# Operand copies in pairs of parts, the bound spilled ahead of them, and inverse square roots on VectorE

## The chip, the cores and the metric

The kernel runs on one core of one Trainium2 chip. The metric is the time of one execution on the device in microseconds (us); a kernel's time is the median of several executions. PE is TensorE, DVE is VectorE, ACT is ScalarE, POOL is GpSimd, and SP is the engine whose queue issues nearly all of the DMA transfers here (SPq in the rows).

## The reference

Signals `x` (8 batches, 64 channels, 128 steps, 64 variables) and 77 text tokens a batch become 8 sequences of 64 x 16 + 77 = 1101 rows of 64 features. One block of layers follows, each with a residual:

```python
h = tokens(x, W)                       # patches of 16 steps, rfft, linear
h = concat([h, text_tree(x_txt, ...)]) # a tree of 7 nodes a token, normed at each level
h = h + s4_layer(layernorm(h), ...)    # long convolution by FFT, gelu, linear, gelu, norm
h = h + ffn(layernorm(h), ...)

def ffn(x):                            # nh = ne = 4, d = 16
    sx = einsum('bsh,ndh->bnsd', x, hl_w) + hl_b
    q = einsum('bnsd,neod->bneso', sx, wq)      # 4 experts a head
    k, v = ...                                  # one a head
    scores = einsum('bnesd,bntd->bnest', q, k) * d ** 0.5 + causal
    qkv = einsum('bnest,bntd->bnesd', softmax(scores), v)
    gs = softmax(gate_w of all four experts' outputs)
    hn = layernorm(sum over e of qkv * gs + resid)
    hx = fc2(relu(fc1(hn))) + hn
    fout = layernorm(hx)                        # per head, 16 features
    return fout * softmax(fout @ fgate_w.T)
```

## The kernel before

There are three stages. The front stage (to about 415 us) makes the tokens, the text tree and the taps of the long convolution, and loads the weights on SP. The scan stage (to about 677 us) norms all rows (L744 and `norm_rows`) and does the convolution and its linear part. The attention stage takes the rest.

Of the loads at the head of the front stage, those of the token weights (L231, two) have 18 rows of many short pieces, those of `x` (L255) 64 rows.

In the attention stage a batch's 1101 rows are padded to LP = 1152, nine tiles of 128. The stage runs in periods p = -1 to 8, written out per engine by the position s = 0 to 91 (SPAN = NH x NU = 4 heads x 23 units). In a period PE interleaves the scores and sums of batch p, the projections of batch p+1 (the prologue, `pro`) and the norm, fc1, fc2 and gate of batch p-1 (the epilogue, `prev`). PE follows its written order; DVE, POOL and SP each work their queues in order. PE hands results over in two PSUM banks, which DVE empties (`free`), so PE waits when DVE is late. POOL sets the causal masks on the exponentials (L1844) and takes the square roots (L1825) at given s.

Scores are bf16 products of split numbers: Q and K each exist as three bf16 parts (t = 0, 1, 2), and six products of parts (`TERMS_Q`, `TERMS_K`) are summed by stacking 6 x 16 rows on the contraction side, with one further row for a bound that is taken off before the exponential. DVE writes the parts to `qs` and `ks`. SP spills them to DRAM (`qk_parts_b`, L1610 to L1615), waits for the landing (L1617), and copies them back for each head to the operand tiles `qop` and `kop` (L1625, L1626): 12 copies, one for each term and side, each to 16 partitions. A Q copy has its source as 16 rows of four pieces of LP, for the rows of a head lie in DRAM in the order of expert, then feature. For head 0 SP then waits for the bound's tile `mt` (L1628), spills it (L1630), and waits for that (L1632). One copy per head brings the bound row (L1633). PE waits for the 13 copies of a head before its first score. Then SP issues the head's four mask loads (`mk`, L1642), after the fourth head the stores of a finished batch (L1647), and in the next period's code the load of the batch's rows `hb` (L1600) and of `hr` (L1605).

Roots: DVE computes a variance (L1983, L2100), POOL raises it to -0.5 (`root`, L1825), and DVE scales by it. `FXNORM` is the norm after the experts are mixed (variance at s = 11, POOL's two halves at s = 18 and 20, scaling L2061 at 23), `XNORM` the norm of `hb` (L2066 on, s = 29, 31, 35), `LASTNORM` the one after fc2 (s = 43; 51 and 53; 57), and `RNORM` one in period 0 alone. POOL waits for the variance in order, among its masks.

Of the kernel before, what the change touches and what calls it, by code (L numbers as in the profile page):

```python
# [8 lines left out]
I32 = mybir.dt.int32  # L9
# [5 lines left out]
P = 128  # L15
B, C, T, V = 8, 64, 128, 64
D = 64
# [24 lines left out]
def rows(ap, n):  # L42

    return bass.AP(ap.tensor, ap.offset, [[0, n], *[list(x) for x in ap.ap]])

# [69 lines left out]
def stage_front(nc, t, w, h1d, krev_d):  # L115
# [5 lines left out]
    with ExitStack() as ctx:  # L121
# [105 lines left out]
        with nc.Block() as block:  # L227
            @block.sync
            def _(sp):
# [49 lines left out]
                for n in range(NH):  # L279
                    r = slice(HD * n, HD * n + HD)  # L280
                    o = HD * n
                    sp.dma_start(w.wbd[r, D * n:D * n + D], t["L0_ffn_wq"][n].rearrange("e o d -> d (e o)"), allow_slow_non_contiguous=True).then_inc(weights, 16)
                    sp.dma_start(w.wbd[r, 256 + o:272 + o], t["L0_ffn_wk"][n].rearrange("o d -> d o"), allow_slow_non_contiguous=True).then_inc(weights, 16)
                    sp.dma_start(w.wbd[r, 320 + o:336 + o], t["L0_ffn_wv"][n].rearrange("o d -> d o"), allow_slow_non_contiguous=True).then_inc(weights, 16)
# [5 lines left out]
                sp.dma_start(w.blkq[:], t["c_blkq"]).then_inc(weights, 16)  # L290
# [29 lines left out]
                sp.wait_ge(weights, 16 * 82)  # L320
# [293 lines left out]
def stage_ssm(nc, t, w, h1d, krev_d, h2d):  # L614
# [4 lines left out]
    with ExitStack() as ctx:  # L619
# [21 lines left out]
        s_h, dve, pv, pr = sem("h_loaded"), sem("u_steps"), sem("u_var"), sem("u_rstd")  # L641
# [11 lines left out]
        with nc.Block() as block:  # L653
# [85 lines left out]
            @block.gpsimd  # L739
            def _(pool):  # L740
                pool.memset(mh[:], -0.5).then_inc(mh_ok, 1)
                pool.wait_ge(mh_ok, 1)
                pool.wait_ge(pv, 1)
                pool.tensor_tensor(stat[:, 3], stat[:, 2], mh[:], ALU.pow).then_inc(pr, 1)  # L744
                with pool.Fori(0, D // (2 * HC)) as it:
                    pool.wait_ge(lv, it + 1)
                    pool.sem_inc(side, 1)
                    pool.tensor_tensor(stl[:, 3], stl[:, 2], mh[:, 0:NA], ALU.pow).then_inc(lr, 1)

                def root(q):  # L750
# [12 lines left out]
                finish(1)  # L763
                root(3)
                finish(2)

            @block.vector
            def _(v):
# [10 lines left out]
                for n in range(NH):  # L779
# [12 lines left out]
                norm_rows(nc, v, ch, pv, pr, 1, ut[:, :, 2:2 + NA, :].rearrange("p d a b -> p a b d"),  # L792
                          hh[:], sq[:], stat, NG, cut=B)
                ch.wait()
# [58 lines left out]
TERMS_Q = (0, 1, 0, 2, 0, 1)  # L853
TERMS_K = (0, 0, 1, 0, 2, 1)
# [581 lines left out]
def stage_ffn_bounded(nc, w, h2d, out, flag_d):  # L1436
# [13 lines left out]
    mt_d = nc.dram_tensor("bound_part", (B, HE, LP), BF16).ap()  # L1450
    xsrc = lambda b: h2d[b].rearrange("(a p) d -> p a d", p=P)
    with ExitStack() as ctx:
# [12 lines left out]
        mh = sb("b_mh", [P, 4 * NA])  # L1465
# [39 lines left out]
                 "variance", "rstd", "parts_ready", "mask_ready", "bound_ready", "values_put", "scored", "exped", "masked", "summed",  # L1505
                 "sums_copied", "logits", "logits_exped", "gate_logits", "gate_exped", "result", "stored", "spilled", "passed",
                 "pool_passed", "sp_passed", "mh_ready", "xn_ready", "fx_ready",
                 "flag_ready", "bad_ready", "flag_done", "const_ready")
        (late_ok, rn_ok, r_load, h_load, hr_load, full, free, dve, var, rstd, parts, mask_ok, bound_ok, vput, scored, exped, masked,
         summed, acc_free, logit, logit_exp, glogit, gate_exp, result, stored, spilled, passed, pool_passed, sp_passed,  # L1510
         mh_ok, xn_ok, fx_ok, flag_ready, bad_ready, flag_ok, const_ok) = (sem("b_" + n) for n in names)
# [53 lines left out]
        def norms_before(p):  # L1565
            if isinstance(p, int) and p <= 0:
                return 1 + p
            return p * 5 - 2 if isinstance(p, int) and p == B else p * 5 - 1

# [16 lines left out]
        with nc.Block() as block:  # L1586
            @block.sync
            def _(sp):
# [5 lines left out]
                def run(p, att, pro, prev):  # L1594
# [11 lines left out]
                    if pro:  # L1606
# [9 lines left out]
                        sp.wait_ge(spilled, c * 64 + 64)  # L1616
                        sp.sem_inc(sp_passed, 1)  # L1617
                        for n in range(NH):
                            if att:

                                sp.wait_ge(scored, p * NUB + (n + 1) * NU)
                                sp.sem_inc(sp_passed, 1)
                            for i, (qp, kp) in enumerate(zip(TERMS_Q, TERMS_K)):
                                r = slice(HD * i, HD * i + HD)
                                sp.dma_start(qop[r, n], qk[qp, D * n:D * n + D].rearrange("(e o) q -> o e q", o=HD)).then_inc(placed[n], 16)  # L1625
                                sp.dma_start(kop[r, n], qk[kp, 2 * P + HD * n:2 * P + HD * n + HD]).then_inc(placed[n], 16)  # L1626
                            if n == 0:
                                sp.wait_ge(bound_ok, c + 1)  # L1628
                                sp.sem_inc(sp_passed, 1)
                                sp.dma_start(mt_, mt[:]).then_inc(spilled, 16)  # L1630
                                sp.wait_ge(spilled, c * 64 + 80)
                                sp.sem_inc(sp_passed, 1)  # L1632
                            sp.dma_start(qop[KT:KT + 1, n], rows(mt_[NE * n:NE * n + NE], 1)).then_inc(placed[n], 16)  # L1633

                            sp.wait_ge(mask_ok, 3 * c + 3)
                            sp.sem_inc(sp_passed, 1)
                            if att:
                                sp.wait_ge(acc_free, p * 3 * NH + 3 * n + 5)
                            else:
# [16 lines left out]
            def _(pe):  # L1656
# [21 lines left out]
                def scores(p, u):  # L1678

                    n, un = divmod(u, NU)  # L1680
                    if un == 0:
                        pe.wait_ge(placed[n], (p + 1) * (13 * 16))
# [135 lines left out]
            def _(pool):  # L1818
                pool.memset(mh[:], -0.5).then_inc(mh_ok, 1)
                pool.wait_ge(mh_ok, 1)  # L1820

                def root(c, st, lo, hi):

                    pool.wait_ge(var, c)
                    pool.tensor_tensor(st[:, 3, lo:hi], st[:, 2, lo:hi], mh[:, lo:hi], ALU.pow).then_inc(rstd, 1)  # L1825

# [20 lines left out]
                def run(p, att, pro, prev):  # L1847
                    norms = 0
                    for s in range(SPAN):
                        if att:  # L1850
                            mask(p, s)
                        for when, st, n, on_ in ((FXNORM, stat, NA * NH, prev), (RNORM, stat, NA * NH, att and not prev), (XNORM, statx, NA, pro), (LASTNORM, stat, NA * NH, prev)):
                            if on_ and s in when[1]:
                                i, m = when[1].index(s), n // len(when[1])
                                norms += i == 0
                                root(variances(p) + norms, st, i * m, (i + 1) * m)
                    if not att and not prev:
                        pool.wait_ge(rstd, 1)
# [9 lines left out]

                def variances(p):
                    if isinstance(p, int) and p <= 0:  # L1870
                        return 1 + p
                    return p * 3 - 1 if isinstance(p, int) and p == B else p * 3
# [6 lines left out]
            def _(v):  # L1879
# [17 lines left out]
                FULL_STEPS = 88  # L1897
# [6 lines left out]
                def empty(p, base, kind, c):  # L1904
# [33 lines left out]
                    elif kind == "feat":  # L1938
# [4 lines left out]
                        if i == 0:  # L1943

                            v.wait_ge(spilled, (p + 1) * 64 + 16)
# [33 lines left out]
                def centred_variance(src, sq, st, n, d, eps):  # L1979
# [3 lines left out]
                    ts(st[:, 2, 0:n], st[:, 0, 0:n], 1.0 / d, eps, ALU.mult, ALU.add).then_inc(var, 1)  # L1983
# [30 lines left out]
                def run(p, att, pro, prev):  # L2014
                    k[0], first[0] = 0, parity(p)
                    base = jobs_before(p)
                    roots0 = norms_before(p)
                    at = jobs(att, pro, prev)
                    for s in range(SPAN):
# [31 lines left out]
                        if att and not prev and s == RNORM[0] + 3:  # L2051
                            ch.step(red(stat[:, 0], tmp[:], AX.X, ALU.add))
                            ts(stat[:, 2], stat[:, 0], 1.0 / D, EPS, ALU.mult, ALU.add).then_inc(var, 1)
                        if att and not prev and s == RNORM[2]:
                            v.wait_ge(rstd, roots0 + 2)
# [3 lines left out]
                        if prev and s == FXNORM[2]:  # L2059
                            v.wait_ge(rstd, roots0 + 2)  # L2060
# [9 lines left out]
                        if pro and s == XNORM[2]:  # L2070
                            v.wait_ge(rstd, roots0 + 2 * att + 1)
# [24 lines left out]
                        if s == LASTNORM[0]:  # L2096
# [3 lines left out]
                            ts(stat[:, 2], stat[:, 0], 1.0 / HD, FEPS, ALU.mult, ALU.add).then_inc(var, 1)  # L2100
                        if s == LASTNORM[2]:
                            v.wait_ge(rstd, roots0 + 4 + pro)
# [48 lines left out]
def consts():  # L2151
# [13 lines left out]
    for e in range(NE):  # L2165
# [3 lines left out]
        "c_blkq": (heads[:, None, None] + 8 * np.arange(2)[None, :, None]) == np.arange(16),  # L2169
        "c_blkk": (np.arange(D) // 16)[:, None] == np.arange(16) // 4,  # L2170
# [36 lines left out]
```

## Time and profile before

| | |
|---|---|
| median of 3 runs (lowest to highest) | 2010.24 us (1994.3 to 2013.34) |
| the profiled execution | 2007.25 us |
| its span | 2005.5 us |
| TensorE's mean granted clock over the span | 0.781 of full |
| busy in the span: PE, DVE, ACT, POOL | 73%, 44%, 36%, 28% |
| periods 1 to 5 | 154 to 156.5 us each |

A busy share over the whole span mixes stages with different limits, so the waits are read by place: which wait ends last in front of an instruction. A wait is put down to the semaphore that came last. In windows, a DMA share of 1 means that all 16 DMA engines are busy; packets may overlap, so it can pass 1.

### The profile page before, as it was taken

To read this page: it belongs to the slowest core of one execution; us is meant where nothing else is said; L and a number is where in the kernel's file an instruction comes from. 1 tells how busy PE (TensorE), PEld (TensorE's weight loads), DVE (VectorE), ACT (ScalarE), POOL (GpSimd) and SP (SyncE) were. 2 spreads that over 40 slices of the span, in tenths; PEclk is the share of its full clock that TensorE was granted. 3 is DMA by queue.
4 is the path that set the end of the run, shared out by engine and by line. 5 is a ranking of instruction groups with operands and counts; after the bars stand their busy time and mean duration, and the time that the engine had idled before them with its cause. 6 is when DMAs were issued, how large, how long until landed. Compare 5 with 4: busy or idle time off the path is not lost.

```text
span 2005.5 us, 33558 instructions
## 1 busy us (share of the span) xinstructions
PE 1468.9 (73%) x11700; PEld 720.9 (36%) x11700; DVE 887.6 (44%) x1698; ACT 727.6 (36%) x841; POOL 564.4 (28%) x756
## 2 busy tenths in 40 slices
PE   5731454206999139988989988988998998998963
PEld 5310232106995114433433433433333433433321
DVE  1000145554225583545554464473473473473343
ACT  0000000000123005656456456455456456456640
POOL 3677100102102503223313223223223123233331
PEclk9855677557995558979778788788788788888985
DMA  6500671094850226034026026026017017017000
GB/s 109 99 15 16 115 171 15 0 235 166 301 193 12 65 67 86 10 82 70 10 64 94 7 63 98 1 63 103 1 50 116 1 39 114 14 45 114 1 13 6
DMA packets 147147, 142.69 MB, mean 71 GB/s; under 512 B 85096, under 2 KB 112272, under 8 KB 146974
## 3 DMA queue, kind: packets, MB, share of 16 engines
q1 hardware_dynamic: 127934, 133.51, 31.6%
q10 hardware_dynamic: 14720, 4.87, 1.1%
q0 software_dynamic: 4352, 2.43, 0.8%
q8 instruction: 89, 1.46, 0.4%
q14 instruction: 52, 0.43, 0.1%
HBM read 110.57 MB, written 25.44 MB: 68 GB/s over the span
## 4 chain that ended last, share of the span: by engine, by line
PE 36%; DVE 12%; DMA 5%; issue 5%; POOL 4%; SPq 2%; ACT 2%; DVEq 0%; POOLq 0%; ACTq 0%
PE b_pso L1714 11%; PE b_pss L1690 11%; POOL b_stat L1825 3%; PE b_psm L1741 3%; PE b_psm L1758 2%; DMA qk_parts_b<-b_qs 2%; ACT b_pb L1806 2%; PE b_psm L1770 2%; DMA bound_part<-b_mt 2%; PE b_psm L1753 2%; PE b_psm L1673 1%; PE b_psm L1750 1%; DVE b_rq L1948 1%; PE b_psm L1775 1%; DVE b_qs L1946 1%
## 5 line engine op out<-in xcount | busy, mean ns | idle before, releaser
L1806 ACT ACTIVATE b_pb<-b_pss 128x1024 f32<-128x1024 f32 (+2 forms) x736 | 668.2, 937 | 588.4 <-PE b_pss L1690 454.4
L1844 POOL TENSOR_SCALAR_AFFINE_SELECT b_pb<-b_pb 128x256 f32<-128x256 f32 (+1 forms) x544 | 234.4, 449 | 847.9 <-ACT b_pb L1806 841.2
L1714 PE MATMUL b_pso<-b_pb,b_vop 128*32 128x77 f32 (+4 forms) x5376 | 411.1, 420 | 28.2 <-POOL b_pb L1844 26.9
L1690 PE MATMUL b_pss<-b_qop,b_kop 97*128 97x512 bf16 (+3 forms) x1536 | 380.0, 367 | 54.5 <-DMA b_qop<-bound_part 32.6
L1690 PEld LDWEIGHTS b_pss<-b_qop,b_kop 97*128 97x128 bf16 x1536 | 128.5, 108 | 289.6 <-ACT b_pb L1806 135.0
L1714 PEld LDWEIGHTS b_pso<-b_pb,b_vop 128*32 128x32 f32 x5376 | 122.2, 120 | 231.9 <-issue 143.7
L695 PE MATMUL psc<-tz,ub 128*32 128x128 f32 x2304 | 128.7, 278 | 46.0 <-DVE ub L805 46.0
L695 PEld LDWEIGHTS psc<-tz,ub 128*32 128x32 f32 x2304 | 127.6, 110 | 46.8 <-issue 46.1
L2029 DVE TENSOR_TENSOR b_ofm<-b_pso,b_mk 128x512 f32<-128x512 f32 (+1 forms) x96 | 51.8, 539 | 194.8 <-PE b_pso L1714 192.3
L355 PE MATMUL psy<-stream,g 128*128 128x512 f32 x128 | 80.9, 758 | 59.6 <-issue 51.9
L1825 POOL TENSOR_TENSOR b_stat<-b_stat,b_mh 128x18 f32<-128x18 f32 x34 | 109.0, 3225 | 38.8 <-DVE b_stat L2100 27.3
L1741 PEld LDWEIGHTS b_psm<-w_mixer,b_ofm 128*128 128x128 f32 (+1 forms) x576 | 80.1, 212 | 97.0 <-issue 76.0
L1741 PE MATMUL b_psm<-w_mixer,b_ofm 128*128 128x84 f32 (+1 forms) x576 | 96.7, 311 | 23.1 <-DVE b_ofm L2029 23.1
L1911 DVE COPY b_ot<-b_psm 128x336 f32<-128x336 f32 (+1 forms) x96 | 40.1, 418 | 150.8 <-PE b_psm L1741 150.0
L412 ACT COPY y<-psy 64x512 f32<-64x512 f32 x16 | 9.3, 579 | 204.1 <-remote 148.8
L1758 PE MATMUL b_psm<-b_xt,w_all 65*128 65x384 f32 (+1 forms) x144 | 77.3, 631 | 0.8 <-DVE b_rq L1948 0.3
L355 PEld LDWEIGHTS psy<-stream,g 128*128 128x128 f32 x128 | 29.5, 236 | 106.9 <-issue 104.6
L1688 PE MATMUL b_pss<-b_qop,b_kop 97*128 97x308 bf16 x288 | 65.8, 312 | 0.0
L730 ACT COPY yc<-psc 96x512 f32 x16 | 16.9, 1058 | 132.2 <-PE psc L695 132.2
L362 PE MATMUL pst<-fold,y 128*128 128x64 f32 x128 | 18.4, 311 | 61.6 <-issue 42.7
L452 POOL TENSOR_TENSOR st<-st,mhalf 77x32 f32<-77x32 f32 (+2 forms) x3 | 10.0, 3334 | 176.2 <-DVE st L468 176.2
L449 POOL DMA_INDIRECT go<-to_d,opi x56 | 54.4, 971 | 17.1 <-issue 17.1
(320 smaller groups left out, 1592.5 us busy)
## 6 DMA issues: line engine op xcount, KB each, us to landing
tz<-taps SPq DMA_DIRECT2D x64, 576.0 KB, 4.8
b_qop<-qk_parts_b SPq DMA_DIRECT2D x192, 144.0 KB
stream<-in_x SPq DMA_DIRECT2D x16, 1024.0 KB
qk_parts_b<-b_qs SPq DMA_DIRECT2D x16, 864.0 KB, 5.3
b_kop<-qk_parts_b SPq DMA_DIRECT2D x192, 36.0 KB
b_mk<-b_mskf SPq DMA_DIRECT2D x128, 36.0 KB, 3.8
qk_parts_b<-b_ks SPq DMA_DIRECT2D x8, 432.0 KB, 4.1
h<-h ACTq DMA_DIRECT2D x9, 256.0 KB, 4.1
```

What stands on the lines that cost most here:

```text
L355: mm = pe.matmul(psy[:, k, j, :], g[:, r], x[:, k, 8 * j:8 * j + 8, r * V:(r + 1) * V], start=(r == 0), stop=(r == KB - 1))
L449: pool.indirect_dma_start(go[:, b, j, :], None, to_d, bass.IndirectOffsetOnAxis(ap=opi[:, b, j:j + 1], axis=0)).then_inc(s_gath, 16)
L695: mm = pe.matmul(psc[32 * i:32 * i + 32, g, c, :], ub[:, g, c, o:o + 32], tz[:, k, LP - P - P * dl:LP - P * dl], start=(dl == 0), stop=(dl ...
L1688: mm = pe.matmul(pss[:, u % 2, b, 0:NE * w], lhs, qop[:, n, :, q0:q0 + w], start=True, stop=True, skip_group_check=True)
L1690: mm = pe.matmul(pss[:, u % 2, b, col:col + w], lhs, qop[:, n, e, q0:q0 + w], start=True, stop=True, skip_group_check=True)
L1714: mm = pe.matmul(pso[VW * ee:VW * (ee + 1), (3 * n + x) % 2, q0 - QT * x:q0 - QT * x + w], vop[0:r, j, n, :], pb[0:r, slot_, b, cc:cc + w] ...
L1741: mm = pe.matmul(bank()[0:wd, (a - c[0]) * MIXW:(a - c[0] + 1) * MIXW], ofm[:, (3 * n + x) % 2, (a - c[0]) * P:(a - c[0]) * P + wd], mixer ...
L1758: mm = pe.matmul(bank()[0:m, 0:FB], wall[:, g * P:g * P + m], xt[:, x * FB:(x + 1) * FB], start=True, stop=True)
L1806: nc.scalar.activation(pb[:, s % PB, 0:nb, 0:w], pss[:, s % 2, 0:nb, 0:w], ACT.Exp, scale=float(HD) ** 0.5).then_inc(exped, 1)
L1825: pool.tensor_tensor(st[:, 3, lo:hi], st[:, 2, lo:hi], mh[:, lo:hi], ALU.pow).then_inc(rstd, 1)
L1844: ins = pool.affine_select(out=v_, in_=v_, compare_op=ALU.is_ge, fill=0.0, base=0, pattern=pat, channel_multiplier=-1)
L2029: tt(ofm[:, (3 * n + x) % 2, 0:w], pso[:, (3 * n + x) % 2, 0:w], mk[:, n, QT * x:QT * x + w], ALU.mult).then_inc(acc_free, 1)
```

## The change

Q's weights are loaded so that the rows of a head lie in DRAM in the order of feature, then expert (16 loads for 4, and another table for the sums of squares by head). The copies to the operand tiles are made for two terms at a time: the source has the two parts outermost, then 16 rows, then one run (four pieces of LP for Q, one for K), and the destination is 32 partitions; the terms are put in another order so that each pair is two parts at a fixed distance. SP spills the bound's tile, with a semaphore of its own, after the spills of Q and before it waits for them. All roots of the attention stage and the root at the head of the scan stage are made on DVE by `inverse_root`: an integer first guess and three Newton steps, 12 instructions in a chain, right behind the variance. POOL keeps the masks and some work beside the scan.

```diff
+MAGIC = float(0x5F3759DF)
+
+def inverse_root(nc, ch, out, x, tmp):
+    v, o, i = nc.vector, out.bitcast(I32), x.bitcast(I32)
+    ch.step(v.tensor_scalar(o, i, 1, None, ALU.logical_shift_right))
+    ch.step(v.tensor_scalar(o, o, -1.0, MAGIC, ALU.mult, ALU.add))
+    for scale in (1.0, -2.0, 16.0):
+        ch.step(v.tensor_tensor(tmp, x, out, ALU.mult))
+        ch.step(v.tensor_tensor(tmp, tmp, out, ALU.mult))
+        if scale != 16.0:
+            ch.step(v.scalar_tensor_tensor(out, tmp, -3.0 * scale * scale, out, ALU.add, ALU.mult))
+    ch.step(v.tensor_scalar(tmp, tmp, -0.5 / 4096.0, 1.5 / 16.0, ALU.mult, ALU.add))
+    ch.step(v.tensor_tensor(out, out, tmp, ALU.mult))
...
-                    sp.dma_start(w.wbd[r, D * n:D * n + D], t["L0_ffn_wq"][n].rearrange("e o d -> d (e o)"), allow_slow_non_contiguous=True).then_inc(weights, 16)
+                    for e in range(NE):
+                        sp.dma_start(w.wbd[r, D * n:D * n + D].rearrange("d (o e) -> d o e", e=NE)[:, :, e], t["L0_ffn_wq"][n, e].rearrange("o d -> d o"), allow_slow_non_contiguous=True).then_inc(weights, 16)
...
-                sp.dma_start(w.blkq[:], t["c_blkq"]).then_inc(weights, 16)
+                sp.dma_start(w.blkq[:], t["c_blkqo"]).then_inc(weights, 16)
...
-                pool.wait_ge(pv, 1)
-                pool.tensor_tensor(stat[:, 3], stat[:, 2], mh[:], ALU.pow).then_inc(pr, 1)
...
-                norm_rows(nc, v, ch, pv, pr, 1, ut[:, :, 2:2 + NA, :].rearrange("p d a b -> p a b d"),
-                          hh[:], sq[:], stat, NG, cut=B)
-                ch.wait()
...
+                ch.step(ts(stat[:, 2], stat[:, 0], 1.0 / D, EPS, ALU.mult, ALU.add))
+                inverse_root(nc, ch, stat[:, 3], stat[:, 2], stat[:, 1])
...
-TERMS_Q = (0, 1, 0, 2, 0, 1)
-TERMS_K = (0, 0, 1, 0, 2, 1)
+TERMS_Q = (0, 1, 0, 0, 1, 2)
+TERMS_K = (0, 1, 1, 2, 0, 0)
...
+    pair_of = lambda x, parts, row, dims: bass.AP(x.tensor, x.offset + (parts[0] * (2 * P + D) + row) * LP, [[(parts[1] - parts[0]) * (2 * P + D) * LP, 2], *dims])
...
-                        sp.wait_ge(spilled, c * 64 + 64)
+                        sp.wait_ge(bound_ok, c + 1)
+                        sp.sem_inc(sp_passed, 1)
+                        sp.dma_start(mt_, mt[:]).then_inc(bound_spilled, 16)
+                        sp.wait_ge(spilled, c * 48 + 64)
                         sp.sem_inc(sp_passed, 1)
                         for n in range(NH):
...
-                            for i, (qp, kp) in enumerate(zip(TERMS_Q, TERMS_K)):
-                                r = slice(HD * i, HD * i + HD)
-                                sp.dma_start(qop[r, n], qk[qp, D * n:D * n + D].rearrange("(e o) q -> o e q", o=HD)).then_inc(placed[n], 16)
-                                sp.dma_start(kop[r, n], qk[kp, 2 * P + HD * n:2 * P + HD * n + HD]).then_inc(placed[n], 16)
+                            for i in range(0, len(TERMS_Q), 2):
+                                r = slice(HD * i, HD * i + 2 * HD)
+                                sp.dma_start(qop[r, n], pair_of(qk, TERMS_Q[i:i + 2], D * n, [[NE * LP, HD], [1, NE * LP]])).then_inc(placed[n], 16)
+                                sp.dma_start(kop[r, n], pair_of(qk, TERMS_K[i:i + 2], 2 * P + HD * n, [[LP, HD], [1, LP]])).then_inc(placed[n], 16)
                             if n == 0:
-                                sp.wait_ge(bound_ok, c + 1)
-                                sp.sem_inc(sp_passed, 1)
-                                sp.dma_start(mt_, mt[:]).then_inc(spilled, 16)
-                                sp.wait_ge(spilled, c * 64 + 80)
+                                sp.wait_ge(bound_spilled, c * 16 + 16)
                                 sp.sem_inc(sp_passed, 1)
...
-                        pe.wait_ge(placed[n], (p + 1) * (13 * 16))
+                        pe.wait_ge(placed[n], (p + 1) * (7 * 16))
...
-                def root(c, st, lo, hi):
-
-                    pool.wait_ge(var, c)
-                    pool.tensor_tensor(st[:, 3, lo:hi], st[:, 2, lo:hi], mh[:, lo:hi], ALU.pow).then_inc(rstd, 1)
-
...
-                FULL_STEPS = 88
+                FULL_STEPS = 127
...
-                    ts(st[:, 2, 0:n], st[:, 0, 0:n], 1.0 / d, eps, ALU.mult, ALU.add).then_inc(var, 1)
+                    ch.step(ts(st[:, 2, 0:n], st[:, 0, 0:n], 1.0 / d, eps, ALU.mult, ALU.add))
+                    inverse_root(nc, ch, st[:, 3, 0:n], st[:, 2, 0:n], st[:, 1, 0:n])
...
                         if prev and s == FXNORM[2]:
-                            v.wait_ge(rstd, roots0 + 2)
                             tt(fx[:], mix[:], bcast(stat[:, 3], HD), ALU.mult).then_inc(fx_ok, 1)
...
-                            ts(stat[:, 2], stat[:, 0], 1.0 / HD, FEPS, ALU.mult, ALU.add).then_inc(var, 1)
+                            ch.step(ts(stat[:, 2], stat[:, 0], 1.0 / HD, FEPS, ALU.mult, ALU.add))
+                            inverse_root(nc, ch, stat[:, 3], stat[:, 2], stat[:, 1])
                         if s == LASTNORM[2]:
-                            v.wait_ge(rstd, roots0 + 4 + pro)
```

## Rows read from the trace of the kernel before

**Rows 1.** Busy time of each engine in period 1, from the windows by period.
```profile
core 0: us, PE busy (x) PEld busy (x) DVE busy (x) ACT busy (x) POOL busy (x), PEclk, DMA share, GB/s
893.50:1049.30 155.80, 140.15 (x1071) 56.70 (x1071) 80.82 (x172) 84.08 (x95) 44.05 (x73) 0.83 0.30 52
```

**Rows 2.** Waits by engine and releaser: us in total, times, longest us.
```profile
PE b_pss L1690 <- DMA b_qop<-bound_part: 32.6, 7, 6.3
PE b_pss L1690 <- issue: 18.9, 1, 18.9
DVE b_fx L2061 <- POOL b_stat L1825: 25.7, 8, 6.5
SPq L318 <- DVE kr L575: 13.9, 1, 13.9
```

**Rows 3.** Timeline from period 1 to 2: start, us, operation [idle before <-releaser].
```profile
1032.59 0.75 DVE L2088 TENSOR_SCALAR b_mt<-b_bound 16x1152 bf16<-16x1152 f32 x1
1035.39 0.37 SPq L1625 DMA_DIRECT2D b_qop<-qk_parts_b  x1
1041.99 0.34 SPq L1630 DMA_DIRECT2D bound_part<-b_mt  x1
1047.54 0.24 SPq L1633 DMA_DIRECT2D b_qop<-bound_part  x1
1049.33 1.03 PE L1690 MATMUL b_pss<-b_qop,b_kop 97*128 97x512 bf16 x2 [4.68 <-DMA b_qop<-bound_part]
1082.42 0.42 SPq L1600 DMA_DIRECT2D b_hb<-h  x1
```

**Rows 4.** Windows: spills, operand copies, the token weights' load, loads of x.
```profile
1031.00:1033.00 2.00, 1.94 (x13) 0.37 (x12) 1.91 (x3) 1.97 (x3) 0.00 (x0) 1.00 1.01 386
1041.00:1043.00 2.00, 1.90 (x34) 0.83 (x34) 0.69 (x1) 1.23 (x3) 0.47 (x2) 1.00 1.10 138
3.50:6.00 2.50, 0.00 (x0) 0.00 (x0) 0.00 (x0) 0.00 (x0) 0.00 (x0) 1.00 0.79 87
20.00:36.00 16.00, 11.79 (x56) 12.13 (x57) 0.00 (x0) 0.00 (x0) 8.83 (x10) 1.00 1.14 195
```

**Rows 5.** DMA issues: count, KB each, median us from issue to landing.
```profile
b_qop<-qk_parts_b SPq DMA_DIRECT2D x192, 144.0 KB
b_kop<-qk_parts_b SPq DMA_DIRECT2D x192, 36.0 KB
b_hb<-h SPq DMA_DIRECT2D x8, 288.0 KB, 3.3
```

**Rows 6.** Timeline of period 2 around the norm of hb and the last norm.
```profile
1092.70 0.74 DVE L2066 TENSOR_REDUCE b_statx<-b_hb 128x9 f32<-128x576 f32 x1
1098.45 0.86 PE L1770 MATMUL b_psm<-b_fxt,w_fcw 65*64 65x384 f32 x2 [0.17 <-DVE b_ot L1911]
1122.87 0.51 DVE L1911 COPY b_ot<-b_psm 128x336 f32<-128x336 f32 x1 [1.15 <-PE b_psm L1741]
1123.43 0.69 PE L1750 MATMUL b_psm<-w_all,b_xt 65*128 65x64 f32 x2 [0.34 <-DVE b_ot L1911]
```

**Rows 7.** Timeline of period 2 around Pool's first roots, and one window behind them.
```profile
1073.85 6.40 POOL L1825 TENSOR_TENSOR b_stat<-b_stat,b_mh 128x18 f32<-128x18 f32 x2
1074.69 0.69 DVE L2029 TENSOR_TENSOR b_ofm<-b_pso,b_mk 128x512 f32<-128x512 f32 x1 [5.14 <-PE b_pso L1714]
1080.76 0.48 PE L1714 MATMUL b_pso<-b_pb,b_vop 77*32 77x77 f32 x8 [1.99 <-POOL b_pb L1844]
1081.00:1085.00 4.00, 3.70 (x24) 2.29 (x16) 2.02 (x4) 1.02 (x1) 1.28 (x3) 0.50 0.68 160
```

**Rows 8.** Timeline: two small VectorE steps, one behind the other.
```profile
1033.86 0.20 DVE L2114 TENSOR_TENSOR b_gs<-b_gs,b_mx 128x36 f32<-128x36 f32 x1
1034.09 0.20 DVE L2115 TENSOR_TENSOR b_stat<-b_stat,b_gs 128x36 f32<-128x36 f32 x1
```

**Rows 9.** Timeline: VectorE behind Pool's root before the scan, and in the tail.
```profile
458.47 7.90 DVE L611 TENSOR_TENSOR ut<-hh,stat 128x4608 f32<-128x4608 f32 x1 [12.08 <-POOL stat L744]
1990.37 0.31 DVE L2105 TENSOR_TENSOR b_tmp<-b_fo,b_stat 128x144 f32<-128x144 f32 x1 [6.51 <-POOL b_stat L1825]
```

More of the change, by code:

```diff
@@ L319, in _ @@
                 sp.wait_ge(kr_stored, 16)
-                sp.wait_ge(weights, 16 * 82)
+                sp.wait_ge(weights, 16 * 94)
             @block.tensor
@@ L640, in stage_ssm @@
         psw = ps("f_psw", [P, 512])
-        s_h, dve, pv, pr = sem("h_loaded"), sem("u_steps"), sem("u_var"), sem("u_rstd")
+        s_h, dve = sem("h_loaded"), sem("u_steps")
         s_tz = [sem(f"taps{k}_loaded") for k in range(2 * HC)]
@@ L791, in _ @@
                 v.wait_ge(s_h, 16 * B)
-                norm_rows(nc, v, ch, pv, pr, 1, ut[:, :, 2:2 + NA, :].rearrange("p d a b -> p a b d"),
-                          hh[:], sq[:], stat, NG, cut=B)
-                ch.wait()
+                ch.step(red(stat[:, 0], hh[:], AX.X, ALU.add))
+                ch.step(ts(stat[:, 1], stat[:, 0], -1.0 / D, None, ALU.mult))
+                ch.step(tt(hh[:], hh[:], bcast(stat[:, 1], D), ALU.add))
+                ch.step(tt(sq[:], hh[:], hh[:], ALU.mult))
+                ch.step(red(stat[:, 0], sq[:], AX.X, ALU.add))
+                ch.step(ts(stat[:, 2], stat[:, 0], 1.0 / D, EPS, ALU.mult, ALU.add))
+                inverse_root(nc, ch, stat[:, 3], stat[:, 2], stat[:, 1])
+                ch.step(tt(ut[:, :, 2:2 + NA, :].rearrange("p d a b -> p a b d"), hh[:].rearrange("p (a b) d -> p a b d", b=B),
+                           bcast(stat[:, 3].rearrange("p (a b) -> p a b", b=B), D), ALU.mult))
                 v.wait_ge(s_hl, 16 * B)
@@ L1464, in stage_ffn_bounded @@
         statx = sb("b_statx", [P, 4, NA])
-        mh = sb("b_mh", [P, 4 * NA])
         xt = sb("b_xt", [D + 1, LP])
@@ L1504, in stage_ffn_bounded @@
         names = ("late_ready", "resid_normed", "resid_loaded", "h_loaded", "h_again", "bank_full", "bank_free", "vector_steps",
-                 "variance", "rstd", "parts_ready", "mask_ready", "bound_ready", "values_put", "scored", "exped", "masked", "summed",
-                 "sums_copied", "logits", "logits_exped", "gate_logits", "gate_exped", "result", "stored", "spilled", "passed",
-                 "pool_passed", "sp_passed", "mh_ready", "xn_ready", "fx_ready",
+                 "parts_ready", "mask_ready", "bound_ready", "values_put", "scored", "exped", "masked", "summed",
+                 "sums_copied", "logits", "logits_exped", "gate_logits", "gate_exped", "result", "stored", "spilled", "bound_spilled", "passed",
+                 "pool_passed", "sp_passed", "xn_ready", "fx_ready",
                  "flag_ready", "bad_ready", "flag_done", "const_ready")
-        (late_ok, rn_ok, r_load, h_load, hr_load, full, free, dve, var, rstd, parts, mask_ok, bound_ok, vput, scored, exped, masked,
-         summed, acc_free, logit, logit_exp, glogit, gate_exp, result, stored, spilled, passed, pool_passed, sp_passed,
-         mh_ok, xn_ok, fx_ok, flag_ready, bad_ready, flag_ok, const_ok) = (sem("b_" + n) for n in names)
+        (late_ok, rn_ok, r_load, h_load, hr_load, full, free, dve, parts, mask_ok, bound_ok, vput, scored, exped, masked,
+         summed, acc_free, logit, logit_exp, glogit, gate_exp, result, stored, spilled, bound_spilled, passed, pool_passed, sp_passed,
+         xn_ok, fx_ok, flag_ready, bad_ready, flag_ok, const_ok) = (sem("b_" + n) for n in names)
         placed = [sem(f"b_head{n}_placed") for n in range(NH)]
@@ L1563, in parity @@
             return jobs_before(p if isinstance(p, int) else 1) % 2
[L1565 to L1568, printed above, removed]
         def periods(eng, run):
@@ L1818, in _ @@
             def _(pool):
-                pool.memset(mh[:], -0.5).then_inc(mh_ok, 1)
-                pool.wait_ge(mh_ok, 1)
-                def root(c, st, lo, hi):
-                    pool.wait_ge(var, c)
-                    pool.tensor_tensor(st[:, 3, lo:hi], st[:, 2, lo:hi], mh[:, lo:hi], ALU.pow).then_inc(rstd, 1)
                 def mask(p, u):
@@ L1847, in run @@
                 def run(p, att, pro, prev):
-                    norms = 0
                     for s in range(SPAN):
@@ L1851, in run @@
                             mask(p, s)
[L1852 to L1856, printed above, removed]
                     if not att and not prev:
-                        pool.wait_ge(rstd, 1)
                         pool.memset(kop[KT:KB_], -1.0).then_inc(late_ok, 1)
@@ L1867, in run @@
                         pool.memset(ot[:], 1.0).then_inc(late_ok, 1)
[L1869 to L1872, printed above, removed]
                 periods(pool, run)
@@ L1943, in empty @@
                         if i == 0:
-                            v.wait_ge(spilled, (p + 1) * 64 + 16)
+                            v.wait_ge(spilled, (p + 1) * 48 + 16)
                         ch.step(cp(dst(0), bank()[0:m, 0:FB]))
@@ L2016, in run @@
                     base = jobs_before(p)
-                    roots0 = norms_before(p)
                     at = jobs(att, pro, prev)
@@ L2052, in run @@
                             ch.step(red(stat[:, 0], tmp[:], AX.X, ALU.add))
-                            ts(stat[:, 2], stat[:, 0], 1.0 / D, EPS, ALU.mult, ALU.add).then_inc(var, 1)
+                            ch.step(ts(stat[:, 2], stat[:, 0], 1.0 / D, EPS, ALU.mult, ALU.add))
+                            inverse_root(nc, ch, stat[:, 3], stat[:, 2], stat[:, 1])
                         if att and not prev and s == RNORM[2]:
-                            v.wait_ge(rstd, roots0 + 2)
                             tt(h4[:], h4[:], bcast(stat[:, 3], D), ALU.mult).then_inc(rn_ok, 1)
@@ L2059, in run @@
                         if prev and s == FXNORM[2]:
-                            v.wait_ge(rstd, roots0 + 2)
                             tt(fx[:], mix[:], bcast(stat[:, 3], HD), ALU.mult).then_inc(fx_ok, 1)
@@ L2070, in run @@
                         if pro and s == XNORM[2]:
-                            v.wait_ge(rstd, roots0 + 2 * att + 1)
                             tt(xn[:], hb[:], bcast(statx[:, 3], D), ALU.mult).then_inc(xn_ok, 1)
@@ L2099, in run @@
                             ch.step(red(stat[:, 0], t64.rearrange("p a n d -> p (a n) d"), AX.X, ALU.add))
-                            ts(stat[:, 2], stat[:, 0], 1.0 / HD, FEPS, ALU.mult, ALU.add).then_inc(var, 1)
+                            ch.step(ts(stat[:, 2], stat[:, 0], 1.0 / HD, FEPS, ALU.mult, ALU.add))
+                            inverse_root(nc, ch, stat[:, 3], stat[:, 2], stat[:, 1])
                         if s == LASTNORM[2]:
-                            v.wait_ge(rstd, roots0 + 4 + pro)
                             r3 = st4(3)
@@ L2169, in consts @@
         "c_blkq": (heads[:, None, None] + 8 * np.arange(2)[None, :, None]) == np.arange(16),
+        "c_blkqo": (4 * (np.arange(P) // 64) + np.arange(P) % 4)[:, None, None] + 8 * np.arange(2)[None, :, None] == np.arange(16),
         "c_blkk": (np.arange(D) // 16)[:, None] == np.arange(16) // 4,
```

## The prediction

> **What bounds the kernel now.** I read the windows by period first. In a steady period of the attention stage PE is busy 140.15 of 155.8 us, VectorE 80.82, Pool 44.05 and the DMA engines 0.30 of their time [rows 1]: PE sets the pace, and a change is worth what it takes from, or adds to, the waits in which PE stands. The waits name those that the diff touches [rows 2]: 32.6 us in seven starts of a period, where the scores wait for the bound row of head 0 (4.7 each; before period 0 the same wait is booked as issue, 18.9), and 25.7 us in which VectorE waits for Pool's root, 6.5 of them once. Then the timeline around one start [rows 3]: once the spills of Q have landed, the first operand copy is issued at 1035.39, the bound's spill only behind all twelve copies at 1041.99, the bound row at 1047.54, and the first score runs at 1049.33. Heads 1 to 3 follow, and the next batch's rows (hb) are asked for at 1082.42.
>
> **What the copies cost.** Of DMA windows I read the share beside the rate [rows 4]. The spills run at 386 GB/s with a share of 1.01, 24.1 GB/s per engine. The operand copies have a share of 1.10 too but move 138 GB/s: all sixteen engines work, crowded on the 16 partitions that one copy writes. A head has 6 x 144 + 6 x 36 KB = 1080 KB, 1.106 MB [rows 5], so about 8.0 us. The change moves the same bytes in six copies; the slowest count of the source becomes 2 (the two parts), of the destination 32 partitions, where both were 16. How many engines serve such a copy no row of before shows. The ends: sixteen engines at the spills' rate, 1.106 MB / 386 = 2.9 us a head; two engines, one for each part, 1.106 / (386 x 2/16 = 48.3) = 22.9 us; and two engines at the pace that one keeps in today's copies (138/16 = 8.6 GB/s), 64 us. The nearest row is the load of the token weights, whose slowest count is 18: alone on the queues it has a share of 0.79 where the loads of x, with a slowest count of 64, reach 1.14 [rows 4]. So work is not spread over all sixteen whatever the shape: 18 rows would be enough for each engine to have one, and yet engines seem to be left out. I take two engines, and the middle price: two writers on separate sets of 16 partitions don't crowd as sixteen do on one. 22.9 us a head, 91.6 for four.
>
> The Trainium skill, "DMA: Bandwidth & Descriptors", in "Why a DMA increments its semaphore by 16 and not by 1" and again under "Rules for kernel authors", states this outright: a transfer uses the largest number of engines up to 16 that divides the slowest count above 1 of both sides, so an outermost count of 2 confines it to two. By that rule the sum is the one below, 2293, and with sixteen engines the first rival's, 1930; the token weights' share agrees in direction, and no row of before shows a count of 2.
>
> **What that does, in the order of the timeline** [rows 3].
> (a) The start. The spills land as before (first copy 1035.39). With the bound's spill sent ahead of the copies (its tile is done at 1032.59 + 0.75, before the copies start, so SP's new wait holds nothing up; queued behind that wait are only the copies, which wait for the spills anyhow, and the bound's landing, 5.55 us from 1041.99 to 1047.54 now, runs beside the copies), the bound costs nothing more, but the head is there at 1035.4 + 22.9, and PE starts 1.8 after the last copy as now (1047.54 to 1049.33): 1060.1 instead of 1049.3, +10.8. Eight starts: +86.
> (b) The queue behind it. The other three heads are issued without a wait on the transfers, and hb on the same queue behind them. The last head lands at 1035.4 + 91.6 = 1127.0, and hb, whose rows go over all engines, has its share behind it on the two: 1127.0 + 3.3 [rows 5] = 1130.3. VectorE reads hb at 1092.70 today [rows 6], without a wait; by the later start and step (c) that becomes 1092.7 + 10.8 - 4.5 = 1099.0. VectorE works in order, so it stands 31 us, and behind it stand the evictions that PE's two banks need: at 1098.45 PE already waits for one of these [rows 6]. With a little slack, 30 us; seven loads of hb lie behind a batch's copies (periods 0 to 6): +210. After such a stand PE runs at half clock, as the 0.50 in 1081 to 1085 after a much shorter one [rows 7]: +2 each, +14. Head 1 lands at 1081 and is wanted some 37 us after the start, at 1097: free. The bank of masks and the stores ride behind the copies and have half a period.
> (c) The first norm of the attention's output. Pool's two halves take 6.40 us from 1073.85, behind its masks, and the mask that PE wants comes after them: PE waits 1.99 us at 1080.76, and then has half clock in 1081 to 1085 [rows 7]. On VectorE the root follows the variance (done at 1074.69 - 5.14 = 1069.55), where it now idles [rows 7]: 12 chained steps of 0.23 us (0.20 each, started 0.23 apart, at 128x36 [rows 8]; I take the same for 128x72, its cost per step being mostly fixed at these sizes) = 2.8 us. All of Pool's stall goes: 2.0 and, for 3.70 us of work at half clock and a little after it, 2.5, together 4.5, in 7 periods: -31.
> (d) The last norm: VectorE's next eviction starts at 1122.87, 1.15 after the variance, with PE waiting for it at 1123.43 [rows 6]. 2.8 us of steps there make PE 1.6 late: 7 x 1.6 = +11. The norm of hb: 2.8 us ahead of an eviction that PE waits for: between 0 and 2.8, I take 1.7, +12.
> (e) Before the scan VectorE waits 12.08 us for Pool's 11.89 [rows 9], and PE waits for VectorE: 12.1 - 2.8 = -9.3. In the tail nothing hides either root (6.5 us in rows 2, 6.51 in rows 9): 2 x (6.5 - 2.8) = -7.4. Period 0's root and that before it cancel.
> (f) Twelve more weight loads on SP, at some 0.5 us each as for a copy's issue, fall in the front stage ahead of SP's wait of 13.9 us for the taps [rows 2]: nothing; without that cover, +6.
>
> The profiled execution is 2007.25 us, 1.75 beyond its span of 2005.5 and 3 under the median. 2007 + 86 + 210 + 14 - 31 + 23 - 9 - 7 = 2293; I predict 2290.
>
> **Rivals.**
> 1. The six copies spread over all engines: faster. Into 32 partitions they are no slower than now. The head lands by 1044, before PE is done with the last batch, so the start's 4.7 us goes seven times (-33), 6.5 before period 0, some 2 of clock each (-14); with (c) to (e) -24, it gives 2007 - 78 = 1930, or 1935 where the copies keep today's 8.0 us. For it: the destination has 32 partitions, twice today's. Against it: the weights' share.
> 2. Two engines, but only late: hb gets its turn among the copies instead of behind them, or the engines take 33 GB/s each so that four heads are done before hb is wanted. This decides at (1099.0 - 3.3 - 1035.4) / 4 = 15 us a head, 73 GB/s. Then only (a) stays of the loss: 2007 + 86 - 24 = 2070. Against it: the spills show an engine at 24.1 GB/s with its share full [rows 4].
> 3. Four to eight engines: 11.5 us a head or less; the start is about where it is, hb not late, and the roots give 2007 - 24 = 1983, up to 2010 if VectorE's 39 further steps a period (9 us) cost PE more than (d).
> 4. Two engines at today's 8.6 GB/s: 256 us for four heads, more than a period: the copies set the pace, about 2800.
>
> **How the numbers follow.** Forecast 0.65, its own range 2190 to 2420: the low end has no loss of clock and 18 us of standing for hb, the high end 26 us a head (+3 on eight starts, +12 on seven stands, with the clock after them). Rivals: 0.17, 0.11, 0.04, 0.03. The sign hangs on one question, the number of engines. A range of 1980 to 2420 takes in rivals 2 and 3 and leaves rivals 1 and 4 out, 0.20. About one per cent is what a measurement here can tell from no change. Slower by over 1%: 0.65 + 0.11 + 0.03, less 0.01 for a start that is late only in part, 0.78; within 1%: that and half of rival 3, 0.03; faster: the other half and rival 1, 0.19.
>
> **What the changed profile would show.** Right: DMA share near 0.13 of sixteen engines during the copies at about 48 GB/s, first scores of a period waiting over 10 us for the bound row of head 0, a wait of VectorE's first hb line on the load of about 30 us, masks without roots between them, no wait of VectorE for Pool, 2.8 us from variance to scaling. Wrong: a share above 0.5 in the copies, starts without a wait (rival 1), hb there when wanted (rival 2). If the starts are late and PE has no stand around hb, (b) failed; if PE waits at the last norm more than 1.6 us, (d).

## The result and the profile after

| | before | changed |
|---|---|---|
| median (10 runs each) | 2007.25 us | 2298.67 us |
| lowest to highest | 1994.3 to 2016.81 | 2292.0 to 2305.38 |
| span of the profiled execution | 2005.5 us | 2292.5 us |
| mean granted TensorE clock | 0.781 | 0.745 |

The changed kernel is slower: its time is 1.1459 of the kernel's before, 95% interval 1.1426 to 1.1493.

Period 2 in the windows (from head 0's copies to the next batch's; length, then busy time of PE, PEld, DVE, ACT, POOL, clock, DMA share, GB/s):

```profile
1104.00:1302.00 198.00, 141.40 (x1072) 55.18 (x1071) 88.09 (x209) 83.86 (x96) 29.79 (x68) 0.76 0.13 43
```

PE has the work that it had [rows 1], 141.40 us to 140.15, in 198.0 us instead of 155.8. The period grew by 42 us and nearly all of it is standing. The waits (us in total, times, longest) answer to [rows 2]:

```profile
PE b_pss L1709 <- DMA b_qop<-bound_part: 110.9, 7, 16.6
PE b_pss L1709 <- issue: 31.0, 1, 31.0
DVE b_statx L2064 <- DMA b_hb<-h: 199.4, 8, 30.1
PE b_psm L1789 <- DVE b_ot L1910: 189.5, 7, 33.2
PE b_psm L1769 <- DVE b_ot L1910: 14.4, 6, 2.7
PE b_pso L1733 <- POOL b_pb L1855: 13.1, 40, 1.4
SPq L338 <- DVE kr L595: 9.7, 1, 9.7
```

The seven starts wait 15.8 us each for head 0, where they waited 4.7, and the one before period 0 31.0 where it was 18.9. The large new one is VectorE's wait for `hb`, 199.4 us in eight; the first of these (5.1) stands before period 0 and was there before. PE's wait of 189.5 us for an eviction behind it is the same stand, seen from PE. The wait of VectorE for Pool's root has gone from the list. The DMA windows around the start of period 1 (905: spills; the others: copies), answering to [rows 4], and the size of a copy:

```profile
905.00:907.00 2.00, 2.00 (x13) 0.37 (x11) 1.90 (x4) 1.80 (x2) 0.00 (x0) 1.00 1.02 385
924.00:926.00 2.00, 0.00 (x0) 0.00 (x0) 0.00 (x0) 0.00 (x0) 0.00 (x0) 0.50 0.13 50
930.00:932.00 2.00, 0.00 (x0) 0.00 (x0) 0.00 (x0) 0.00 (x0) 0.00 (x0) 0.50 0.12 46
...
b_qop<-qk_parts_b SPq DMA_DIRECT2D x96, 288.0 KB
```

2/16 is 0.125: the copies have two engines at work, at 46 to 50 GB/s, and PE, VectorE and Pool do nothing in those windows. In the timeline from the first copy of a batch on, answering to [rows 3, 6]:

```profile
909.05 0.69 SPq L1647 DMA_DIRECT2D b_qop<-qk_parts_b  x1
930.68 5.13 SPq L1648 DMA_DIRECT2D b_kop<-qk_parts_b  x1
933.78 1.03 PE L1709 MATMUL b_pss<-b_qop,b_kop 97*128 97x512 bf16 x2 [14.88 <-DMA b_qop<-bound_part]
985.65 0.67 SPq L1619 DMA_DIRECT2D b_hb<-h  x1
1001.34 0.75 DVE L2064 TENSOR_REDUCE b_statx<-b_hb 128x9 f32<-128x576 f32 x1 [29.24 <-DMA b_hb<-h]
1008.38 1.54 PE L1789 MATMUL b_psm<-b_fxt,w_fcw 65*64 65x384 f32 x2 [32.34 <-DVE b_ot L1910]
```

The first score runs 24.7 us after the first copy (13.9 before), VectorE's wait for `hb` ends 92.3 us after it, and VectorE, which wanted it 29 us sooner, holds PE.

### The profile page after: what moved, and what is told of

Same layout as the page of the kernel before. It is cut to its first block, busy times and chain, and to the rows that moved or that the text cites. A ratio compares the mean times of both kernels' runs of the same rounds, so it can differ in the third digit from the quotient of the medians.

```text
span 2292.5 us, 33659 instructions
## 1 busy us (share of the span) xinstructions
PE 1474.0 (64%) x11700; PEld 714.0 (31%) x11700; DVE 951.5 (42%) x2010; ACT 726.1 (32%) x841; POOL 430.1 (19%) x712
## 4 chain that ended last, share of the span: by engine, by line
PE 28%; SPq 14%; DVE 11%; DMA 8%; issue 8%; ACT 1%; POOL 1%; DVEq 0%; POOLq 0%; ACTq 0%
PE b_pso L1733 9%; PE b_pss L1709 8%; SPq L1648 5%; DMA b_qop<-bound_part 4%; SPq L1647 3%; SPq L1667 2%; SPq L1661 2%; PE b_psm L1777 2%; DMA b_hb<-h 2%; PE b_psm L1760 2%; DMA qk_parts_b<-b_qs 2%; PE b_psm L1772 1%; ACT b_pb L1825 1%; PE b_psm L1789 1%; PE b_psm L1769 1%
## 5 line engine op out<-in xcount | busy, mean ns | idle before, releaser
L1709 PE MATMUL b_pss<-b_qop,b_kop 97*128 97x512 bf16 (+3 forms) x1536 | 385.6, 370 | 144.8 <-DMA b_qop<-bound_part 110.9
L1733 PE MATMUL b_pso<-b_pb,b_vop 128*32 128x77 f32 (+4 forms) x5376 | 419.2, 426 | 14.0 <-POOL b_pb L1855 13.1
L1789 PE MATMUL b_psm<-b_fxt,w_fcw 65*64 65x384 f32 x48 | 26.8, 647 | 199.1 <-DVE b_ot L1910 189.5
L2064 DVE TENSOR_REDUCE b_statx<-b_hb 128x9 f32<-128x576 f32 x8 | 6.0, 754 | 199.4 <-DMA b_hb<-h 199.4
L1789 PEld LDWEIGHTS b_psm<-b_fxt,w_fcw 65*64 65x64 f32 x48 | 5.5, 161 | 211.7 <-DVE b_ot L1910 192.9
```

The lines of the kernel that those rows point to most:

```text
L1709: mm = pe.matmul(pss[:, u % 2, b, col:col + w], lhs, qop[:, n, e, q0:q0 + w], start=True, stop=True, skip_group_check=True)
L1733: mm = pe.matmul(pso[VW * ee:VW * (ee + 1), (3 * n + x) % 2, q0 - QT * x:q0 - QT * x + w], vop[0:r, j, n, :], pb[0:r, slot_, b, cc:cc + w] ...
L1789: mm = pe.matmul(bank()[0:D, 0:FB], fcw[:, i, :], (hx1 if i else fxt)[:, c * FB:(c + 1) * FB], start=True, stop=True)
```

## Experiments

Times are medians; a ratio is to the kernel before, run on the same chip in turn, with its 95% interval. The rows first, hb ahead, the roots alone and the twelve copies ran on one chip, where the kernel before took 2008.58 us, the other four on another, where it took 2004.26; a difference between a run of each is good to some microseconds only.

**Rows first.** One line of the changed kernel:

```diff
-[[(parts[1] - parts[0]) * (2 * P + D) * LP, 2], *dims]
+[dims[0], [(parts[1] - parts[0]) * (2 * P + D) * LP, 2], *dims[1:]]
```

> The changed kernel with two dimensions of the copies' source swapped: the 16 rows first, then the two parts (the rows of the operand tiles are interleaved in the same way for Q and K, which changes no sum). Bytes, runs, number of copies, destination partitions and order of issue stay. Theory (the count of 2 in front confines a copy to two engines): sixteen engines serve it, four heads take under 35 us, no period starts late, hb is there when wanted: 1930 to 1950 us. Rival (the long runs, the 32 partitions or the six copies themselves are slow): about 2299, as the changed kernel.

1981.3 us, 0.9852 (0.9786 to 0.9917). The order of the two dimensions decides, and with it the engine count: 317 us went with the swap, at the same bytes, copies and destination partitions. A window of its copies:

```profile
1028.00:1030.00 2.00, 1.85 (x26) 0.71 (x18) 0.37 (x1) 1.23 (x3) 0.77 (x2) 1.00 0.97 216
```

All engines, 216 GB/s into 32 partitions (138 into 16 before, in shorter runs). But the time is not the 1930 to 1950 expected, nor the 1930 that rival 1 gave. The waits show where a part of the difference lies:

```profile
PE b_pss L1709 <- issue: 32.6, 6, 14.6
PE b_psm L1769 <- DVE b_ot L1910: 15.8, 6, 3.0
PE b_psm L1789 <- DVE b_ot L1910: 15.1, 7, 3.0
```

Five starts, those of periods 2 to 6, still wait, 3.6 us each ((32.6 - 14.6) / 5), with no operand named, which rival 1 let go; and PE waits 31 us for evictions behind two of the root chains, where step (d) had 23.

**Four rows first.** The same with each copy cut in four, so that the count in front is 4:

```diff
-r = slice(HD * i, HD * i + 2 * HD)
...
+for j in range(0, HD, 4):
+    r = slice(HD * i + 2 * j, HD * i + 2 * j + 8)
...
```

> The kernel with the rows first, with each paired copy cut in four, each of four rows of two parts: the count in front is 4, 24 copies a head. Theory (the count in front is the number of engines): during the copies a DMA share near 0.25 and some 97 GB/s, a head in 11 us or in its issues, 24 x 0.65 = 16 us; hb late by some 10 us: 2020 to 2120 us. Rival (a copy uses sixteen engines unless the count is 2): a share well over 0.5.

2285.07 us, one run. The share is as the theory has it:

```profile
914.00:916.00 2.00, 0.00 (x0) 0.00 (x0) 0.00 (x0) 0.00 (x0) 0.00 (x0) 0.50 0.24 66
930.00:932.00 2.00, 2.00 (x20) 0.39 (x12) 1.68 (x7) 1.77 (x3) 0.00 (x0) 1.00 0.25 69
DVE b_statx L2065 <- DMA b_hb<-h: 218.4, 8, 35.4
```

0.24 and 0.25 are 4/16; nine windows of 2 us between 901 and 979 lie at 0.17 to 0.28, none near 0.5. (A copy now has 8 destination partitions too, so this run alone does not part the count from them; the rows first against the changed kernel do, for there both have 32.) The time missed the expectation of 2020 to 2120 by far: 66 to 69 GB/s instead of 97, and SP needs 19 us a head for its 24 copies, bound row and masks, so `hb` was issued at 977.68, 77.5 us after the first copy at 900.15, and the stands are longer than with two engines. SP's 24 issues take 15.9 us, which alone allows no more than 1.106 MB / 15.9 = 70 GB/s, so what four engines would do with a faster issue is not shown.

**hb ahead of the copies.** The changed kernel, still on two engines, with the load of `hb` taken out of its place at the head of a period (the first batch's stands alone there) and put here:

```diff
+                        if not last:
+                            sp.wait_ge(xn_ok, c + 2)
+                            sp.dma_start(hb[:], xsrc(c + 1)).then_inc(h_load, 16)
                         sp.wait_ge(spilled, c * 48 + 64)
```

> The changed kernel, copies on two engines as they are, with the load of the next batch's rows (hb) issued ahead of a batch's operand copies and not behind them. Theory (hb lies behind the copies on the two engines and VectorE stands for it): seven stands of 27 us go, with some 2 us of clock each, and the late starts stay: about 2095 us. Rival (VectorE stands for another reason, or the stand only moves on to a later head's operands): above 2200.

2093.52 us, 1.0407 (1.0345 to 1.0469): 205 us of the 291 went, as expected, and the late starts stayed:

```profile
PE b_pss L1716 <- DMA b_qop<-bound_part: 111.4, 7, 16.4
DVE b_statx L2071 <- DMA b_hb<-h: 5.1, 1, 5.1
```

**The roots alone.** The changed kernel with the twelve copies and the bound's spill in the old place:

> The changed kernel with the copies and the bound as before: what is left is the roots on VectorE and the other order of Q's rows in memory. Theory: steps (c) to (e) of the prediction, -31 + 23 - 17 = -24, so 1983 us against 2007. Rival (VectorE's 39 further steps a period lie in PE's path): 2000 to 2020.

2007.46 us, 0.9992 (0.9959 to 1.0025): the time is the rival's. Its waits, and two windows of period 2, one at the attention's norm and one behind the norm of `hb`:

```profile
PE b_psm L1789 <- DVE b_ot L1910: 16.7, 7, 3.0
PE b_psm L1769 <- DVE b_ot L1910: 15.4, 6, 2.7
PE b_pso L1733 <- POOL b_pb L1855: 14.9, 45, 1.4
1066.00:1076.00 10.00, 9.58 (x143) 5.09 (x140) 4.56 (x10) 7.82 (x10) 3.68 (x9) 1.00 0.91 129
1088.00:1098.00 10.00, 8.78 (x28) 1.56 (x28) 2.18 (x5) 3.48 (x4) 0.00 (x0) 0.66 0.00 0
```

The stand at the attention's norm is gone, and with it the half clock there (1.00, which was 0.50 in [rows 7]). But a stand of 2.4 us behind the chain for `hb` has come, and the half clock with it. (A mean clock of 0.66 over 10 us is 6.8 us at half clock.) Over periods 2 to 5, reckoned so from the mean clocks of windows, the stretch from 24 to 40 us behind the first score had 4.3 us a period at half clock before and has none; the stretch from 40 to 62 us had 0.9 and has 6.2. In this kernel the stand was moved, and the half clock went along.

**Twelve copies, bound ahead.**

> The changed kernel with the twelve copies of before, each of 16 rows, in the place of the six; the bound's spill stays ahead of them and the roots stay on VectorE. Theory (only the engine count is bad): no stand around hb; twelve issues of 0.5 us and 8 us a head let a period start 3 to 4 us earlier than before, and the roots give 24: 1945 to 1965 us. Rival (the bound ahead makes SP's queue wait and brings nothing): equal to the kernel with the roots alone within 5 us.

1999.24 us, 0.9935 (0.9901 to 0.9969): 8 us under the roots alone, with intervals that overlap a little. The theory had some 20 to 40, the rival at most 5; neither came. The starts still wait, most with no operand named:

```profile
PE b_pss L1709 <- issue: 44.6, 6, 17.2
PE b_pss L1709 <- DMA b_qop<-bound_part: 3.4, 2, 1.9
```

That is 5.5 us in each of five, the starts of periods 2 to 6; those of periods 1 and 7 wait 1.9 us and less, for the bound row. So the bound was not what those five waited for in the first place, or not alone.

**Roots later.** Rows first, with two chains moved in VectorE's order (`root=False` leaves the chain out of `centred_variance`):

```diff
-centred_variance(hb[:], tmp[:, 3 * NA:, :], statx, NA, D, EPS)
+centred_variance(hb[:], tmp[:, 3 * NA:, :], statx, NA, D, EPS, root=False)
+                        if pro and s == XNORM[0] + 4:
+                            inverse_root(nc, ch, statx[:, 3, 0:NA], statx[:, 2, 0:NA], statx[:, 1, 0:NA])
...
+                        if s == LASTNORM[0] + 2:
                             inverse_root(nc, ch, stat[:, 3], stat[:, 2], stat[:, 1])
```

> The kernel with the rows first, with two of VectorE's root chains moved to a later position of its own order: hb's from s = 29 to 33, the last norm's from 43 to 45, where VectorE was idle 6 and 3 us. Theory (step (d) was sized too low: in the kernel with the rows first PE waits 15.1 and 15.8 us for the evictions behind these chains): some 28 us go, 1953 against 1981. Rival (39 more steps a period cost their time wherever they stand): 1975 to 1985.

1935.39 us, 0.9672 (0.9598 to 0.9745): more than the 28 us expected, namely 46 under the rows first by the medians and some 36 by the two ratios, with the same 39 further steps a period. The waits behind them fell from 31 us to 6, and the stretch behind `hb`'s norm runs at full clock. The last three rows are the stretch from 40 to 62 us behind the first score of period 3, in the kernel before, with the rows first, and here:

```profile
PE b_psm L1769 <- DVE b_ot L1910: 3.5, 6, 1.1
PE b_psm L1789 <- DVE b_ot L1910: 2.8, 7, 0.6
1064.00:1074.00 10.00, 9.31 (x65) 4.34 (x68) 5.82 (x10) 5.21 (x6) 2.38 (x7) 1.00 0.01 2
...
1245.05:1267.05 22.00, 19.89 (x121) 7.31 (x124) 12.31 (x22) 11.96 (x12) 4.14 (x7) 1.00 0.01 2
1233.21:1255.21 22.00, 18.30 (x94) 5.99 (x89) 10.23 (x28) 8.95 (x9) 2.34 (x6) 0.84 0.00 1
1205.62:1227.62 22.00, 20.53 (x143) 8.71 (x142) 12.98 (x32) 11.89 (x13) 3.11 (x8) 1.00 0.01 2
```

Over periods 2 to 5 that stretch has 7.0 us a period at half clock with the rows first and 0.9 here. If half of such time is lost, that is an estimated 3 us a period, 21 in seven; with the 25 us of waits it comes to the 46.

**Copies alone.** The kernel before with the paired copies, rows first, and the bound ahead, roots on Pool:

> The kernel before with the six paired copies, rows first, and the bound ahead, and all roots on Pool as they were. Theory (the two parts of the change add up): 2007 - 26 = 1981 us, the same as with the roots on VectorE, which by themselves gave nothing. Rival (Pool's roots hide part of what the copies give, or the other way round): more than 10 us off.

1961.49 us, 0.9779 (0.9709 to 0.9849). Not the 1981 of adding up: the copies alone give 43 us, and with the roots as the change places them 27. With the roots placed later the pair gives 69.

**No loop.** Roots later, with periods 1 to 6 written out on all engines:

```diff
-            with eng.Fori(0, B - 2) as it:
+            for it in range(B - 2):
```

> The kernel before this one in the list, with periods 1 to 6 written out instead of looped, on all engines. Theory (what is left of the late starts, 3.6 us in five of them with no operand late, is PE fetching its instructions anew after the loop's jump): five starts without a wait, 18 us and some clock: 1925 to 1940. Rival (the wait is for the bound row or for ScalarE): within 5 us of the kernel with the roots later.

1897.77 us, 0.9424 (0.9331 to 0.9518), below the range expected; the four executions lie between 1872.16 and 1902.21. The first row is a start of the kernel with the roots later, the others are the wait of that kernel and of this one:

```profile
1016.06 1.03 PE L1709 MATMUL b_pss<-b_qop,b_kop 97*128 97x512 bf16 x2 [4.14 <-issue]
PE b_pss L1709 <- issue: 32.1, 6, 14.4
PE b_pss L1709 <- issue: 14.2, 1, 14.2
```

Five of the six waits are gone, and with six periods in a loop there are five jumps back. The starts that no jump precedes, of periods 1 and 7, did not wait in any kernel with the rows first. So the rest of a late start was the loop's jump. The loop was taken from all engines at once, so whether PE's own jump or another engine's holds it is not shown. That PE fetches its instructions anew there is argued, from the place and from three packets of the instruction queues in 5 us around such a gap (1031 to 1036 with the rows first); no run shows it by itself. Of the 38 us, the jumps account for 18; how the other 20 divide between clock and the rest is open.

This kernel beats both: 5.8% under the kernel before, with the changed kernel's copies (rows first), its bound ahead, its roots (two of them placed later), and no loop.

## Why the prediction was right, point by point

The forecast was 2290 and the median 2298.67. The mechanism was right, and so were its large terms within a tenth. That the sum came within 9 us is luck: two errors of about 20 us each cancelled, the copies at 291 instead of 310 and the roots at nothing instead of -24.

**The copies.** Two engines at 48.3 GB/s: the windows show shares of 0.12 and 0.13 at 46 to 50 GB/s. The choice among the ends (2.9, 22.9 or 64 us a head), for which no row of before had a count of 2, was the middle one, and the first copy to first score took 24.7 us against the 24.7 of 22.9 + 1.8. The Trainium skill's rule ("DMA: Bandwidth & Descriptors", "Why a DMA increments its semaphore by 16 and not by 1") is borne out at three counts: 2, 4 and 16 in front gave shares of 0.13, 0.25 and 0.97.

**(a) The start,** +86: (110.9 - 32.6) over seven starts is 11.2 each, with 12.1 before period 0, in all 90.

**(b) hb behind the copies,** +210 and +14 for the clock: VectorE stood (199.4 - 5.1) / 7 = 27.8 us a time where I had 30, and moving the load gave back 205 where 224 were forecast. One sentence of the step was wrong: the other heads' copies do not go out "without a wait on the transfers". SP's issues stretch to 5 us behind the two engines, so that `hb` was issued only 76.6 us after the first copy (47.0 before) and landed at 92.3, where the step had 94.9. The queue held the load at its issue for the most part, and not at the engines; the time is the same.

**(c) the attention's norm,** -31: mis-sized. PE's wait for the masks behind Pool's roots fell by 12.0 us (26.9 to 14.9; seven times the 1.7 for the 2.0 of the step), and the half clock went from that place, but PE stood again behind the next chain and lost it there. With the chains later the step's 4.5 us a period do not show either: in the profiled executions the four periods from the start of period 2 to that of period 6 take 598.2 us with the roots later and 596.3 with the copies alone. The 26 us between these two kernels lie ahead of that stretch and behind it; some 17 of them are step (e)'s, and where the other 9 come from is open.

**(d) The last norm and hb's,** +23: mis-sized too. The direct waits are 31 us with the rows first, and moving the chains gave 36 to 46. The term counted PE's lateness and left out the half clock behind `hb`'s chain. In the changed kernel PE waits 2.4 us at the last norm (14.4 in six), over the 1.6 that the prediction gave as the sign that (d) failed.

**(e) The root before the scan and the two of the tail,** -17: the first score of period 0 of the roots alone is at 744.5 instead of 753.9, -9.4. A chain of 128x72 took 3.1 us from its first step (443.66) to the scaling (446.76), for 2.8. The two roots of the tail end 2.7 us after their variances where Pool took 6.5. Right.

**(f) The weight loads,** nothing: SP's wait for the taps fell from 13.9 to 9.7 us: the twelve loads cost 4.2 of the cover, and nothing of the time.

So (c) to (e) made -24 in the forecast and nothing in the run of the roots alone (-1, -8 to +5), and the copies made 291 us (2298.67 - 2007.46) where 310 were forecast. **Rivals 1 and 3** fell with the engine count, but the first was also priced wrong: it let the whole 4.7 us of a start go, and in five of the seven 3.6 of them are the loop's jump, which the trace of before hides behind the bound's wait because that one ended last (there the five starts behind a jump waited 4.7 to 6.3 us, the other two 2.8 and 3.9). **Rival 2** is the kernel with `hb` ahead: 2093.52, for the 2070 of its sum, which took the roots' -24 in; its 33 GB/s an engine falls short of its own condition, for 73 GB/s on two engines are 36.5 each.

## What to carry to other kernels

Read a copy's source and destination from the outside in: of two dimensions that could stand in front, put the one that sixteen divides there, and look at the DMA share in a window of that copy. A wait that ends last can hide another of nearly the same length (here the bound's over a loop's jump), so taking it away is worth the difference, which only a run with both gone shows. Work moved to an engine with time to spare is priced by its place in that engine's order, with the half clock that a stand of PE brings: the same steps cost 36 to 46 us at s = 29 and 43 that they did not at 33 and 45.

## What the runs showed of the hardware

For copies from DRAM that SP issued, a count of 2 in front gave a share of 0.12 to 0.13, 46 to 50 GB/s; 4: 0.25, 66 to 69, no faster than SP's issues allow; 16: 0.97, 216 into 32 partitions, and 1.10, 138 into 16 in shorter runs [rows 4]. SP's issue of a paired copy took 0.6 to 0.7 us at the head of a batch and up to 5.1 behind two busy engines. A jump back of the loop cost PE 3.6 us of standing, 3.0 to 4.1 in single ones. With twelve copies to 16 partitions on the engines the same starts waited 5.5 us; that the traffic lengthens the jump would fit, and was not tried.
